# Edge outputs of two groups summed by a scan and fetched from a table, instead of scattered by matmul; bias rows and edge sort in other operand forms

### What is the reference?

```python
# x: (16, 512, 128), adj: (512, 512); everything float32
h = relu(layernorm(x))
h0 = h @ fc_in_w.T + fc_in_b
for _ in range(8):                                   # Euler steps
    h0 = h0 + dt * (alph * 0.5 * (adj @ h0 - h0) + h0 @ w_eff - h0 + h)
x = x + h0
h = relu(layernorm(x))
Xq, Xv = h @ W_lin.T, h @ W_val.T                    # 4 heads of 32
e = (a * leaky_relu(Xq[:, src] + Xq[:, dst])).sum(-1) + log(adj[src, dst] + eps)
attn = softmax of e over the edges with the same src    # 256 edges
Y = segment_sum(attn * Xv[:, dst], src)              # 512 nodes
out = x + Y @ W_out.T
```

### Which lines change?

For groups 0 and 1 the second half of `body` no longer scatters. VectorE sums the weighted values of the edges with the same source by a running scan over the sorted edges (`weigh_sum`), so that the last edge of each node holds the node's sum. `project_out` runs on these sums; ScalarE copies the result out (`sums_out`), a DMA writes it as rows of a table in HBM, and one body later GpSimd fetches for each node the row of its last edge, or a row of zeros (`gather_sums`), and VectorE adds it to X (`add_sums`). Group 2, in the last body, and group 3 still scatter by matmul. The first two products of `powers(g + 1, 0)` move ahead of the second cube stage, and several pieces of a body are put in another order. The loop over groups 1 and 2 is unrolled. The square root and four VectorE steps of the layer norm are replaced by a power of -0.5 on GpSimd. The bias table's high and low halves lie in one stationary operand, so each product is two matmuls and not three; the edge sort's matmuls are float32r and not float32.

```diff
+        y_rows = nc.dram_tensor("y_rows", (E + 1, W), F32, kind="Internal").ap()
...
             for g in range(NG):
+                if g > 1:
+                    sp.wait_ge(S.y_added, (g - 1) * NT)
+                    sp.dma_start(out_d[g - 2], X[:, g - 2, :, :, :]).then_inc(S.stored, 16)
...
+                        if g and t == 0:
+                            if g > 1:
+                                sp.wait_ge(S.y_added, (g - 1) * NT)
+                            sp.wait_ge(S.y_out, g * ET)
+                            sp.dma_start(y_rows[1:E + 1, :].rearrange("(t p) w -> p t w", p=P), yf[:, :, :]).then_inc(S.y_stored, 16)
...
+            def rstd(o, var, count, done, cols=slice(0, GB * NT)):
+                pool.wait_ge(var, count)
+                pool.tensor_tensor(o, lnw[:, 3, cols], expo[:, 0:cols.stop - cols.start], ALU.pow).then_inc(done, 1)
...
+            def gather_sums(g):
+                pool.wait_ge(S.h_sum, (g + 2) * ET)
+                pool.wait_ge(S.y_stored, (g + 2) * 16)
+                for t in range(NT):
+                    pool.indirect_dma_start(
+                        rows[:, t, :], None, y_rows,
+                        bass.IndirectOffsetOnAxis(ap=yidx[:, t:t + 1], axis=0)).then_inc(y_in[t], 16)
             def body(g, last):
                 gather_rows(g)
                 x0_norm(g, 2)
+                row_rstd(g - 1)
+                pool.wait_ge(S.h_t, g * 2 * ET)
                 x0_norm(g, 3)
+                if g > 1:
+                    gather_sums(g - 2)
...
             def setup_bias_cube(i):
-                    mm = product(PL[0][0:Q * i + 4, :], Uh[:, m, 0:Q * i + 4], Ul[:, m, 0:Q * i + 4],
-                                 M3h[:, m, :], M3l[:, m, :], m == 0, m == NT - 1)
+                    pe.matmul(PL[0][0:Q * i + 8, :], U[:, m, 0:Q * i + 8], M3h[:, m, :], start=(m == 0), stop=False)
+                    mm = pe.matmul(PL[0][0:Q * i + 8, :], U[:, m, 0:Q * i + 8], M3l[:, m, :], start=False, stop=(m == NT - 1))
...
-            ecolb = sb("ecolb", [P, 2, ET, P], F32, middle_scope)
-            perm = sb("perm", [P, ET, E], F32, middle_scope)
+            ecolb = sb("ecolb", [P, 2, ET, P], F32R, middle_scope)
+            perm = sb("perm", [P, ET, E], F32R, middle_scope)
...
             def body(g, last):                       # TensorE
-                powers(g, 0)
+                powers(g, 0, 2, 3)
                 powers(g, 1)
                 blocks(g, 0)
                 powers(g, 2)
-                blocks(g, 1, 0, 2)
+                blocks(g, 1)
                 gather(l, 0)
                 gather(l, 1)
-                blocks(g, 1, 2, NT)
+                powers(g, 3, 0, 2)
                 project(l, 0)
...
                 spread(l, 0)
                 spread(l, 1)
                 cube(g, 3, 1)
-                project_out(l, 0)
-                project_out(l, 1)
                 if last:
+                    project_out(l, 0)
+                    project_out(l, 1)
                     end_cube(0)
                     end_cube(1)
-                for t in range(NT):
-                    if not last:
+                    for t in range(NT):
+                        scatter(t)
+                else:
+                    powers(g + 1, 0, 0, 2)
+                    cube(g, 0, 2)
+                    project_out(l, 0)
+                    project_out(l, 1)
+                    for t in range(1, NT):
                         cube(g, t, 2)
-                        if t:
-                            scatter(l, t - 1, False)
-                for t in range(0 if last else NT - 1, NT):
-                    scatter(l, t, last)
...
-            with pe.Fori(1, NG - 1) as g:
-                body(g, False)
-            body(NG - 1, True)
+            for g in range(1, NG):
+                body(g, g == NG - 1)
...
+            def weigh_sum(g, p):                     # VectorE
+                dve.wait_ge(S.av_m, g * 2 + (p + 1))
+                for b in range(2):
+                    mm = scan(vv[:, 2 * p + b, :], same[:, 0:E], vv[:, 2 * p + b, :], 0.0, ALU.mult, ALU.add)
+                mm.then_inc(S.av_f, 1)
...
-            def edge_out(g, t):
-                dve.wait_ge(S.y_hi, g * ET + (t + 1))
+            def edge_out(t):
+                dve.wait_ge(S.y_hi, t + 1)
                 low(Gl[:, t, :], PL[t][:, :], Gh[:, t, :]).then_inc(S.y_lo, 1)
+            def add_sums(g, t):
+                dve.wait_ge(y_in[t], (g + 1) * 16)
+                tt(xg(g, None, t), xg(g, None, t), rows[:, t, :].rearrange("p (b d) -> p b d", b=GB), ALU.add).then_inc(S.y_added, 1)
...
             def body(g, last):                       # VectorE
                 l = g - 1
-                powers(g, 0)
-                powers(g, 1, 0, 1)
-                x0_low(g, 2)
-                powers(g, 1, 1, 2)
+                powers(g, 0, 2, 3)
+                powers(g, 1, 0, 2)
                 row_stats(l, 0)
                 row_stats(l, 1)
                 powers(g, 1, 2, 3)
                 row_stats(l, 2)
                 blocks(g, 0, 0, 1)
                 row_stats(l, 3)
+                x0_low(g, 2)
+                blocks(g, 0, 1, 2)
                 row_mean(l)
```

More of the change, by code:

```diff
@@ L82, in gnn_two_layers @@
         far = sb("far", [GH, E + 1], BF16)
-        same = sb("same", [GH, E + 1], BF16)
+        same = sb("same", [P, E + 1], BF16)
         mean1 = sb("mean1", [P, NG * GB * NT])
@@ L141, in gnn_two_layers @@
         Cl = sb("Cl", [P, NT, W], F32R)
+        with ExitStack() as leaving:
+            yf = sb("yf", [P, ET, W], F32, leaving)
         Gh = sb("Gh", [P, 2, 2 * E], F32R)
@@ L187, in gnn_two_layers @@
             [sem(f"end_{n}{h}") for h in range(2)] for n in "ln var std soft shift exp full".split()]
+        y_in = [sem(f"y_in{t}") for t in range(NT)]
         rows_in = [sem(f"rows_in{i}") for i in range(2 * ET)]
@@ L238, in end_softmax, with power_bank @@
                     Ch[0:Q + GH, 1, 0:E])
+        def power_bank(g, b, j):
+            if b == 0 and j == 2 and not (type(g) is int and g == 0):
+                return PZ[0]
+            return VB[j]
         def gather_bank(b, last):
@@ L329, in _, with first_rstd, row_rstd, end_rstd @@
                 pool.tensor_tensor(Ml[:, t, :, :], Mf[:, t, :, :], Mh[:, t, :, :].bitcast(F32), ALU.subtract).then_inc(S.m_lo_first, 1)
[L331 to L335, removed]
+            def rstd(o, var, count, done, cols=slice(0, GB * NT)):
+                pool.wait_ge(var, count)
+                pool.tensor_tensor(o, lnw[:, 3, cols], expo[:, 0:cols.stop - cols.start], ALU.pow).then_inc(done, 1)
+            def first_rstd(g):
+                n = GB * NT
+                rstd(rstd1[:, g * n:(g + 1) * n], S.ln1_var, g + 1, S.ln1_std)
+            def row_rstd(g):
+                rstd(norm2[:, 1, :], S.ln2_var, g + 1, S.ln2_std)
+            def end_rstd(h):
+                cols = slice(HALF * h, HALF * h + HALF)
+                rstd(norm2[:, 1, cols], end_var[h], 1, end_std[h], cols)
             def add_bias(g):
@@ L393, in body @@
                     x0_norm(g + 1, 1)
+            pool.memset(expo[:, :], -0.5).then_inc(S.iota_done, 1)
+            pool.wait_ge(S.iota_done, 9)
+            for g in range(NG):
+                first_rstd(g)
+            pool.wait_ge(S.ed_flat, 1)
+            for t in range(ET):
+                pool.indirect_dma_start(
+                    picked[:, t:t + 1], None, adj.rearrange("n (m o) -> (n m) o", o=1),
+                    bass.IndirectOffsetOnAxis(ap=flat[:, t:t + 1], axis=0)).then_inc(S.ed_picked, 16)
             pool.wait_ge(S.tb_out, 1)
             add_bias(0)
+            pool.wait_ge(S.ln1_std, NG)
+            pool.wait_ge(S.yidx_done, 1)
             for g in range(1, NG):
@@ L489, in setup_bias_columns @@
                 pe.wait_ge(S.u_sb, i + 2)
-                rows = slice(Q * i, Q * i + 4)
+                rows = slice(Q * i, Q * i + (8 if i else 4))
                 for t in range(NT):
-                    mm = pe.transpose(PL[1][:, 4 * t:4 * t + 4], urow[rows, part(t)], ident[rows, rows])
+                    o = PL[1][:, 4 * t:4 * t + 4]
+                    if i == 0:
+                        mm = pe.transpose(o, urow[rows, part(t)], ident[rows, rows])
+                    else:
+                        pe.matmul(o, urow[rows, part(t)], ident[rows, Q * i:Q * i + 4], start=True, stop=False)
+                        mm = pe.matmul(o, urow[rows, part(t)], ident[rows, Q * i + 4:Q * i + 8], start=False, stop=True)
                 mm.then_inc(S.tb_mm, 1)
@@ L518, in setup_edges @@
                     for t in range(ET):
-                        mm = pe.matmul(PL[1][:, 2 * r:2 * r + 2], perm[:, t, part(r)], colf[:, t, :], start=(t == 0), stop=(t == ET - 1))
+                        mm = pe.matmul(PL[1][:, 2 * r:2 * r + 2], perm[:, t, part(r)], colr[:, t, :], start=(t == 0), stop=(t == ET - 1))
                 mm.then_inc(S.ed_mm, 1)
```

(132 more changed lines are left out.)

190 lines of the change are left out of this document (90 added, 100 removed).

### Where does the old version spend its time?

The page is one execution under the profiler, slowest core; times in us unless marked ns, Lnnn a source line. Parts: engine busy times, 40 slices in busy tenths (PEclk is TensorE's granted clock), DMA queues, the critical chain, the costliest instruction groups (busy, mean ns, idle before and its releaser), DMA issues.

```text
span 436.1 us, 5866 instructions
## 1 busy us (share of the span) xinstructions
PE 406.4 (93%) x2029; PEld 340.2 (78%) x2029; DVE 295.0 (68%) x840; ACT 146.8 (34%) x343; POOL 67.7 (16%) x72
## 2 busy tenths in 40 slices
PE   2899999999999899999999999999999999997655
PEld 2787876889868787888888888888888888895335
DVE  5979675677863794476447943774479446789884
ACT  2462322332123453333134533331245333412521
POOL 4000000001404021033050110330401003122000
PEclk9999999999999999999999999999999999999968
DMA  7800000000014000000260000002500000000202
GB/s 225 310 2 0 0 3 0 2 0 2 0 48 129 17 2 1 2 0 2 72 207 10 0 0 0 0 1 71 195 23 0 2 0 3 0 2 0 96 0 98
DMA packets 14055, 16.62 MB, mean 38 GB/s; under 512 B 1616, under 2 KB 9168, under 8 KB 14032
## 3 DMA queue, kind: packets, MB, share of 16 engines
q1 hardware_dynamic: 12288, 13.05, 9.0%
q0 software_dynamic: 1024, 3.15, 2.3%
q10 hardware_dynamic: 720, 0.13, 0.2%
HBM read 8.99 MB, written 7.34 MB: 37 GB/s over the span
## 4 chain that ended last, share of the span: by engine, by line
PE 78%; DVE 15%; ACT 2%; issue 1%; POOL 1%; DMA 1%; ACTq 0%; DVEq 0%; POOLq 0%
PE bank L408 23%; PE bank L410 22%; PE bank L409 22%; PE bank L634 2%; DVE B L1081 2%; PE bank L546 2%; DVE stats L1195 1%; DMA lr<-in_d 1%; DVE lr L1084 1%; DVE X L1081 1%; PE bank L428 1%; PE bank L481 1%; POOL rows L381 1%; PE bank L676 1%; PE bank L675 1%
## 5 line engine op out<-in xcount | busy, mean ns | idle before, releaser
L1081 DVE TENSOR_TENSOR X<-bank,X 128x128 f32<-128x128 f32 (+4 forms) x104 | 41.5, 401 | 53.7 <-ACT B2h L798 34.4
L408 PE MATMUL bank<-Zh,Vh 128*128 128x384 f32 x192 | 66.6, 347 | 2.5 <-DVE B2l L1081 2.5
L409 PE MATMUL bank<-Zl,Vh 128*128 128x384 f32 x192 | 64.9, 338 | 0.0
L410 PE MATMUL bank<-Zh,Vl 128*128 128x384 f32 x192 | 64.9, 338 | 0.0
L408 PE MATMUL bank<-MT_hi,x0h 128*128 128x512 f32 x128 | 52.3, 409 | 0.0
L410 PE MATMUL bank<-MT_hi,x0l 128*128 128x512 f32 x128 | 50.7, 396 | 0.0
L409 PE MATMUL bank<-MT_lo,x0h 128*128 128x512 f32 x128 | 50.5, 394 | 0.0
L814 ACT ACTIVATE Vh<-bank 128x512 fp32r<-128x512 f32 x48 | 28.2, 594 | 59.7 <-PE bank L410 47.2
L408 PEld LDWEIGHTS bank<-Zh,Vh 128*128 128x128 f32 x192 | 36.0, 188 | 7.0 <-DVE B2l L1081 5.0
L798 ACT ACTIVATE B<-bank 128x128 f32<-128x128 f32 x64 | 17.6, 275 | 65.9 <-PE bank L410 65.9
L1081 DVE TENSOR_TENSOR Vl<-bank,Vh 128x512 fp32r<-128x512 f32 x32 | 22.0, 686 | 25.5 <-ACT Vh L814 25.5
(11 more groups left out here) (286 smaller groups left out, 820.8 us busy)
## 6 DMA issues: line engine op xcount, KB each, us to landing
X<-in_x SPq DMA_DIRECT2D x4, 1024.0 KB, 8.2
x_rows<-X SPq DMA_DIRECT2D x12, 256.0 KB, 2.4
out<-X SPq DMA_DIRECT2D x3, 1024.0 KB, 4.8
A<-in_adj SPq DMA_DIRECT2D x2, 512.0 KB, 4.8
out<-X SPq DMA_DIRECT2D x1, 512.0 KB, 3.6
out<-X SPq DMA_DIRECT2D x2, 256.0 KB, 3.1
rows<-x_rows,gidx POOLq DMA_INDIRECT x12, 4.2
irow<-in_src SPq DMA_DIRECT2D x1, 128.0 KB, 10.2
```

The lines of the kernel that those rows point to most:

```text
L408: pe.matmul(o, ah, bh, start=start, stop=False)
L409: pe.matmul(o, ah, bl, start=False, stop=False)
L410: return pe.matmul(o, al, bh, start=False, stop=stop)
L1081: return dve.tensor_tensor(o, x_, y_, op)
```

### What were the times without the change?

| | |
|---|---|
| median of 3 runs | 439.53 us (438.25 to 440.21) |
| profiled execution, its own time | 438.04 us |
| its span | 436.1 us |
| TensorE matmul busy | 406.4 us, 93% |
| VectorE busy | 295.0 us, 68% |
| ScalarE busy | 146.8 us, 34% |
| GpSimd busy | 67.7 us, 16% |
| chain that ended last, by engine | PE 78%, DVE 15%, ACT 2% |

### Did it help?

Change in run time: -1.5%.

The changed kernel took 432.96 us (median of 4 runs, 430.91 to 433.80) against 439.50 us before (4 runs). The ratio is 0.9848, 95% interval 0.9817 to 0.9878, so the kernel became 1.5% faster, 6.5 to 6.7 us. The forecast was 428.3 us, 11.2 us less than before, with a range of 424.5 to 433.0: the median lies 0.04 us inside it, and two of the four runs (433.4 and 433.8 us) lie outside. The profiled execution took 433.8 us, the longest of the four, and its span is 432.0 us; the profiled one before took 438.04 us, less than its median. So the two traces lie closer together (4.1 us) than the medians (6.5 us).

A forecast was written before the change was run, and what follows sets the result against it. TensorE was taken to bound the kernel: 10.6 us of its work leaves, waits shrink about 1 us, the end norm gives perhaps 0.5 us, stated as about 11.5 us in all. Predicted 428.3 us, range 424.5 to 433.

The forecast's parts named there:

- 32 scatter matmuls: Scatter of two groups, sixteen matmuls each: at 0.235 us apiece, 7.5 us leaves TensorE.
- TensorE bounds the kernel, and its removed work shortens the span: From about 22 to 400 us, each matmul removed shortens the span by its issue interval if other engines keep feeding TensorE.
- The setup: Bias table from 24 matmuls to 16 saves 1.9 us, edge sort 1.5 us; eight tiny bias matmuls cost about 0.3 us.
- the eight matmuls: Tiny bias matmuls that come back on TensorE in the setup, about 0.3 us.
- TensorE's waits on B2l: Split of x0 no longer ahead of the row statistics: these waits, 6.5 us in all, shrink by about 1 us.
- The scans, splits and copies fit into the 6 us between cube and projection: Between third cube stage and output projection, TensorE's about 6 us of powers and cube cover this work.
- VectorE was to get 2 to 3 us more work: Per group four scans (about 0.67 us) and four adds (about 0.69 us), against two splits and the old norm steps.
- The way to the other side: GpSimd's power or row fetches delay VectorE; blocks wait 4 to 5 us per body, 14 us back, about 442 us.
- The shorter norm at the end: Layer norm in the end part, shortened by the change: perhaps 0.5 us gained.

### Why the forecast held in direction and range and missed in size

**The main cause.** The changed kernel is 6.5 us faster, where 11.2 us were forecast, because 32 scatter matmuls, 7.5 us at 0.235 us each, left an engine that is busy 93% of the span, and the setup got 1.9 us shorter, less what new waits took back. In TensorE's timeline the changed kernel was 10.05 us ahead in the last body and had won 14.6 us in all; it gave 10.5 us back on the way (the falls of the lead: 1.8, 2.8 and 2.3 us in the three bodies, 2.0 us ahead of the last cube, 1.1 us in it, 0.5 us behind it). Some 6.9 us of that, by the run with both places mended, lie at two places where the new order of instructions lets an engine idle and then hold up TensorE. With the row normalisations moved ahead on VectorE the kernel took 428.4 us; with ScalarE's rounding of the second pair of batches' weighted values moved ahead in the last body, 429.75 us; with both, 426.18 us, 13.6 us less than before and 6.9 us less than the changed kernel, by the ratios. Of the rest, the adds of the fetched rows hold up TensorE for 1.4 us in bodies 2 and 3, and the split of the fourth batch's x0 for 1.3 us in three bodies.

**How far the range held.** The direction was right for the reason given. That 432.96 us lies in the range, by 0.04 us, is luck: a larger saving than forecast (the heads of the bodies, below) met a larger loss. The forecast's own terms (10.6 us of work off TensorE, 1 us of waits and 0.5 us of the norm at the end) make 12.1 us and not the 11.5 us written there, and 428.3 us is 11.2 us less than before; no step accounts for the difference.

**TensorE bounds the kernel, and its removed work shortens the span.** Right. (The slices of nine tenths end at 392 us and not at 400, and one of them, at 142 to 153 us, is an eight; neither bears on the sum.) With the scatter of the two groups and its adds taken out of the old kernel, and nothing put in, the kernel was 5.9 us faster by the medians. That is less than the 7.5 us of matmuls: they had covered the fetch of the rows, which now came 1.9 us later against TensorE's schedule, and the block matmuls of the first batch of the next two bodies (their heads) grew by 1.1 and 1.3 us, as VectorE idled 3.29 us ahead of the split of x0 and not 1.37 us. The changed kernel has no such stall, though its fetch starts 3.8 to 5.0 us later against that schedule (the forecast had 4): its heads take 6.3 to 6.4 us against 8.1, 7.0 and 6.8 us before. It splits x0 behind the row statistics and runs two products of the next body's `powers` ahead of the second cube stage; which of the two does it was not tried apart.

**The setup was put at 3.1 us (1.9 for the bias cubes, 1.5 for the sort, less 0.3) and brought 1.9 us.** This is the first mis-sized term. The setup's part alone on the old kernel measured 1.9 us (ratio 0.9956, 0.8 to 3.1 us), which alone hardly parts it from 3.1; the traces do. The cubes saved 2 x 0.92 us and the sort 1.7 us, near the forecast, and one clearing less on VectorE 0.4 us; but 0.67 us is lost again in the blocks behind the sort, and the sixteen records of 4-column matmuls that fold the halves take 1.88 us where four transposes took 0.33 us, so 1.55 us and not 0.3 us. The forecast counted the eight matmuls and gave them a price that no row had. The Trainium skill, TensorE: Matmul & The Clock Gate, section "Back-to-back issue gap", gives about 25 ns as the issue floor of small matmuls. In this trace 0.12 us passed from one record to the next, each with a weight load of its own, nearly five times that floor.

**TensorE's waits on B2l, the split that frees the bank of `blocks`, were to shrink by about 1 us, from 6.5 us.** This step failed. They grew to 7.6 us, with 2.7 us of new waits beside them, on the low halves of the weighted values (Gl) and of x0. The heads of the bodies did improve, by 2.8 us in all (8.06, 7.04 and 6.80 us before, 6.44, 6.28 and 6.35 us after). But the second batch's blocks went from 6.4 to 7.5 us in every body: four row normalisations, 4.3 us of VectorE, stand behind a split that waits 2.1 us for ScalarE. Moving them ahead of that split took the three waits of 0.82 us away. The forecast spoke only of the first half of VectorE's new order, the split of x0 behind the row statistics.

**The scans, splits and copies fit into the 6 us between cube and projection.** Right in the bodies that scan: TensorE waits nowhere there, and the stretch is 6.0 us long. In the last body, which does not scan, the same diff puts ScalarE's rounding behind a copy that waits for the cube; TensorE waits 1.4 us, and in two of the three profiles with that wait the granted clock fell to 0.50 behind it, half speed, for some 3.4 us. The forecast had no term for this step. With that one order restored the kernel took 429.75 us, 3.6 us less.

**VectorE was to get 2 to 3 us more work.** It got 4.8 us less (295.0 to 290.2 us). Eight scans (5.1 us) came in and four splits of 0.69 us left; the eight adds (5.3 us) only took the place of eight adds behind the scatter, which the forecast did not set against them; and the 45 small layer norm steps that went took 8.4 us with them, which the forecast named without a number. A scan of 256 elements took 0.672 us on 128 partitions, as the 0.67 us on 16 had promised. By the Trainium skill, DVE: opcode table, instruction layouts, handler registers and perf-mode slots, section "Datapath and trigger behaviour", the built-in scan runs at half throughput; the trace agrees, as a plain add does 512 elements in 0.681 us.

**The way to the other side, the power on GpSimd or the fetches holding VectorE up.** It did not happen in the bodies. The power takes 2.94 us for 128 x 16 elements, but was done at 149.35 us where VectorE came to its result at 151.86 us. There is little room, though: with the normalisations moved ahead VectorE waits 0.2 us for it in each body. In the changed kernel it waits for a power at the start (1.97 us) and in the end part (0.94 us). Without fetches and adds the kernel took 431.74 us, 2.4 us less; the trace shows 1.45 us of that, as the adds stand ahead of the softmax on VectorE in bodies 2 and 3. That is a part of the loss, the smaller one.

**The shorter norm at the end, perhaps 0.5 us.** Right in size: TensorE's waits ahead of the projections of the two halves fell from 2.04 and 1.93 us to 1.50 and 1.74 us, 0.7 us together. In the changed kernel's trace a fall of the clock took it back: a gather of 5.9 us took 7.0 us.

**What stays open.** The unrolled loop and the early powers were not tried alone. Why the clock fell behind the 1.4 us wait in two profiles and not in the third isn't settled; as the clock of an execution that was not profiled is known only as a mean, neither is how much of the 3.6 and 5.1 us is clock. The wait of 0.44 us on the split of x0, in three bodies, was left.

### What carries over to other kernels?

When work leaves the bounding engine, compare the start of the same landmark in both traces: the lead shows where it is won and where it is given back, while the sum of the waits hides it. On in-order engines ask of each moved step what it stands behind: an engine that idles at a wait while the next step's operands are ready is the place to reorder, and here two such moves were worth as much as the change itself. Price tiny matmuls by the count and by a row of their own kind, not by their columns. Two traces also differ in their start and in their clock: take off the lead that stands ahead of the first change, and look at the granted clock before a gain is put down to the edit.

### What did the runs show of the hardware that was not expected?

- A power of a 128 x 16 tile on GpSimd takes 2.94 us and of 128 x 8 1.64 us, near 0.16 us per column and about 0.34 us fixed (worked out from the two); on VectorE a multiplication of 128 x 16 takes 0.17 us.
- 4-column float32 matmuls with 8 rows of contraction start 0.12 us apart (1.88 us for 16 records), half the 0.235 us of a 512-column float32r one.
- The edge sort's 256-column matmuls are 8 records in 1.72 us in float32 and 4 in 0.47 us in float32r: half the records, and each at a bit over half the interval (0.215 and 0.118 us).
- The same wait of 1.4 us of TensorE was followed by a clock of 0.50 in the profiles of the changed kernel and of the one without fetches, and by full clock in the one with the row normalisations ahead.
- A wait of 1.9 to 2.0 us ahead of the last gather, in all eight profiles, was followed by a clock of 0.50 in three of them (the changed kernel, the one with the row normalisations ahead, the old one with the new setup), where that gather took 7.0 to 7.3 us, and by full clock in the other five, where it took 5.7 to 5.9 us.
